# Keys of a cross-attention kernel made as four products of 512 columns and turned, in place of sixteen products of 128 columns

## The chip, the cores and the metric

The kernel runs on the 8 cores of one Trainium2 chip. Each core takes 512 of the 4096 tokens (four cores to a batch) and makes its own keys and values; no core speaks to another. The time is that of the slowest core, in device microseconds. The engines are named TensorE (PE), VectorE (DVE), ScalarE (ACT), GpSimd (POOL) and SyncE (SP), as in the profile.

## The reference, cut to what matters

```python
def reference(x, ctx, mask, W_Q, W_K, W_V, W_O, weight, bias):   # x 2x2048x512, ctx 2x128x512
    q = split_heads(layernorm(x) @ W_Q)        # 16 heads of 32
    k = split_heads(ctx @ W_K)
    v = split_heads(ctx @ W_V)
    scores = where(mask, -inf, q @ k.T / sqrt(32))
    x = x + merge_heads(softmax(scores) @ v) @ W_O
    xd = fp6_round_trip(layernorm(x))          # blocks of 32, a scale each
    wd = fp6_round_trip(weight)
    return x + xd @ wd.T + bias
```

All of it is in fp32. The kernel splits operands in two parts (high and low, each in the rounded format that the trace calls fp32r) where it can, and multiplies high by high, high by low and low by high.

## The kernel before

Each core holds 512 tokens as four tiles of 128 (`TILES`), and 512 features as four chunks of 128 (`KC`). Every engine has its instructions written out in order by hand, and semaphores tie the orders together; no planner moves anything.

*Loads.* SyncE issues all loads in one order (lines 295 to 314): token tile 0, the context, tiles 1 and 2, the first half of the columns of the key weights (`load_keys`, 512 KB), tile 3, the second half, then the query weights in three parts (`wq_in[0]` to `wq_in[2]`), then the weights of the last product, of the values, of the output projection, and the bias.

*Tokens.* For each tile VectorE makes the statistics (line 624) and the variance (lines 615 and 620), GpSimd raises it to the power of -1/2 (line 348), VectorE normalises (`x_norm`, line 631), TensorE turns the tile by four transposes (`xT`, line 871), ScalarE copies the result rounded (`xnT_hi`), and VectorE subtracts that copy from it (`xnT_lo_part`, line 611). The normalisation of tile 2 stands ahead of the statistics of tile 3.

*Keys.* TensorE first reorders and turns the context (line 912), which ScalarE copies to `ctxT`. Then the keys come out already turned (features on partitions): for each chunk `c` of 128 output features, four matmuls with a 128x128 block of key weights as the stationary and `ctxT` as the moving operand, 16 in all of 128 columns each, in plain fp32 (two records each in the trace). The transposes of tiles 2 and 3 stand between the chunks. ScalarE copies the bank to `k2[:, 0]` (semaphore `k_hi`), VectorE subtracts (`k_lo`), GpSimd spreads them over four heads (`diagonal_keys`, line 360, one for each chunk, with the low part of the query weights, `wq_low`, line 355, in between).

*Queries.* The first chunk's product has 12 matmuls of 512 columns (`first_queries`, line 942). Then, for each further chunk, 12 query matmuls (line 952) are mixed with four matmuls of the chunk before (`maxima`, line 970), whose results VectorE reduces to a maximum for each row and head (`row_maxima`, line 705). These use three banks in turn, so a fourth waits for the first one's reduction. VectorE's order there is:

```python
            dve.wait_ge(k_hi, 1)
            lo(k2[:, 1], by_chunk(bank_k), k2[:, 0], k_lo)
            # six small constants: row_pick, same_head, slot_mask, low_rows, neg_low, pick_max
            queries_lo(0)
            w_scales(0)
            for c in range(1, KC):
                row_maxima(c - 1, 0); row_maxima(c - 1, 1)
                queries_lo(c)
                row_maxima(c - 1, 2); row_maxima(c - 1, 3)
                w_scales(c)
```

Behind that come the values (`values`, line 986, four matmuls of 512 columns in fp32 with `ctxT` stationary and the value weights moving), the scores, their exponentials, the weighted values, the projection, and the last product.

## Time and profile before

| | us |
|---|---|
| median of 3 runs (lowest, highest) | 87.07 (86.27, 87.59) |
| the profiled execution | 86.06 |
| its span, slowest core (core 0) | 84.4 |
| spans of the cores 0 to 7 | 84.4, 84.1, 83.8, 83.7, 83.6, 83.5, 84.1, 83.3 |
| busy on core 0: TensorE | 76.5 (91%) |
| VectorE | 63.2 (75%) |
| GpSimd | 45.7 (54%) |
| ScalarE | 37.6 (45%) |

The span runs from the first to the last instruction of a core; the execution's own time has 1.7 us around that of the slowest. Busy shares are averages over stages with different limits. Times within a core are counted from the start of its span.

### The profile page before, as it was taken

To read this page: it belongs to the slowest core of one execution; us is meant where nothing else is said; L and a number is where in the kernel's file an instruction comes from. 1 tells how busy PE (TensorE), PEld (TensorE's weight loads), DVE (VectorE), ACT (ScalarE), POOL (GpSimd) and SP (SyncE) were. 2 spreads that over 40 slices of the span, in tenths; PEclk is the share of its full clock that TensorE was granted. 3 is DMA by queue.
4 is the path that set the end of the run, shared out by engine and by line. 5 is a ranking of instruction groups with operands and counts; after the bars stand their busy time and mean duration, and the time that the engine had idled before them with its cause. 6 is when DMAs were issued, how large, how long until landed. Compare 5 with 4: busy or idle time off the path is not lost.

```text
span 84.4 us, 1436 instructions; the slowest of 8 cores (83.3 to 84.4 us)
## 1 busy us (share of the span) xinstructions
PE 76.5 (91%) x521; PEld 53.0 (63%) x521; DVE 63.2 (75%) x138; ACT 37.6 (45%) x58; POOL 45.7 (54%) x65
## 2 busy tenths in 40 slices
PE   2899957999999998999999997999999989999970
PEld 1457656988676883547373743456888766787760
DVE  2458959698999995995756989953799999706840
ACT  3301322772024149756998785242255366051100
POOL 6502402059993609998054057341017978999920
PEclk9999999999999999999999999999999999999999
DMA  0999989899896100000000000000000000001252
GB/s 9 253 185 261 306 236 355 252 337 318 271 356 70 35 0 0 0 0 0 0 8 0 0 0 8 0 0 0 0 0 4 4 8 0 0 0 73 103 224 98
DMA packets 5305, 7.96 MB, mean 94 GB/s; under 512 B 306, under 2 KB 2610, under 8 KB 5298
## 3 DMA queue, kind: packets, MB, share of 16 engines
q1 hardware_dynamic: 5296, 7.87, 32.7%
q8 instruction: 4, 0.07, 0.3%
q14 instruction: 3, 0.02, 0.1%
q10 hardware_dynamic: 2, 0.00, 0.0%
HBM read 6.82 MB, written 1.05 MB: 93 GB/s over the span
## 4 chain that ended last, share of the span: by engine, by line
PE 52%; DMA 11%; POOL 9%; ACT 8%; DVE 7%; issue 5%; SPq 2%; POOLq 2%; DVEq 0%
DMA x<-in_x 11%; PE scores L878 10%; PE scores L952 9%; PE scores L1001 4%; PE bank L970 4%; PE bank L871 4%; PE scores L942 3%; PE bank L986 3%; POOL xnT_lo L430 3%; PE scores L1100 3%; PE bank L1100 3%; ACT wv_raw L537 3%; PE bank L1032 2%; POOL x L459 2%; PE bank L924 2%
## 5 line engine op out<-in xcount | busy, mean ns | idle before, releaser
L705 DVE TENSOR_REDUCE row_max<-bank 128x4 f32<-128x512 f32 x16 | 9.9, 668 | 0.0
L348 POOL TENSOR_TENSOR rstd<-veps,mhalf 128x1 f32<-128x1 f32 x8 | 4.4, 552 | 8.4 <-DVE veps L620 8.4
L970 PE MATMUL bank<-k_diag,q 128*128 128x512 f32 x16 | 7.7, 490 | 0.0
L397 POOL TENSOR_TENSOR wf_raw<-grid,scl 128x512 f32<-128x512 fp8e4 x4 | 4.2, 1049 | 6.4 <-ACT grid L505 6.4
L386 POOL TENSOR_TENSOR ratio<-wq_raw,rscl 128x512 f32<-128x512 f32 x4 | 4.2, 1052 | 5.7 <-DVE rscl L722 5.7
L430 POOL TENSOR_TENSOR xnT_lo<-xn,xnT_hi 128x512 fp32r<-128x512 f32 x3 | 3.9, 1284 | 6.1 <-DVE xnT_hi L769 3.2
L878 PE MATMUL scores<-wo_hi,xnT_hi 128*128 128x512 f32 x16 | 6.7, 420 | 0.2 <-issue 0.2
L878 PE MATMUL scores<-wo_hi,xnT_lo 128*128 128x512 f32 x16 | 6.3, 394 | 0.0
L878 PE MATMUL scores<-wo_lo,xnT_hi 128*128 128x512 f32 x16 | 6.3, 394 | 0.0
L360 POOL TENSOR_TENSOR k_diag<-k,head_rows 128x512 fp32r<-128x512 f32 x4 | 4.2, 1054 | 3.9 <-ACT k L485 3.9
L885 PE MATMUL bank<-warm_tile 128*128 128x512 bf16 x9 | 4.7, 619 | 1.5 <-DVE warm_tile L634 1.5
L1100 PE MATMUL bank<-wf_hi,k_diag 128*128 128x512 f32 x16 | 5.5, 413 | 0.4 <-ACT k_diag L485 0.3
L1100 PE MATMUL scores<-wf_hi,k_diag 128*128 128x256 f32 (+1 forms) x24 | 5.8, 328 | 0.1
L505 ACT ACTIVATE grid<-ratio 128x512 fp8e4<-128x512 f32 x8 | 5.0, 624 | 1.9 <-POOL ratio L386 1.9
L748 DVE RECIPROCAL ctx_sb<-bank 128x128 f32<-128x128 f32 x4 | 3.8, 958 | 2.0 <-PE bank L1032 2.0
L485 ACT ACTIVATE k_diag<-bank 128x512 fp32r<-128x512 f32 x4 | 2.4, 598 | 6.5 <-PE bank L871 6.5
L459 POOL TENSOR_TENSOR x<-x,bias_rows 128x512 f32<-128x512 f32 x4 | 5.1, 1293 | 0.0
L403 POOL TENSOR_TENSOR wo_lo<-wo_raw,wo_hi 128x512 fp32r<-128x512 f32 x4 | 5.0, 1279 | 0.0
L924 PE MATMUL bank<-ctxT,wk_raw 128*128 128x128 f32 x32 | 4.1, 277 | 0.9 <-DMA wk_raw<-in_L_xattn_W_K 0.9
L397 POOL TENSOR_TENSOR wv_raw<-grid,dscl 128x512 f32<-128x512 fp8e4 x4 | 4.2, 1049 | 1.3 <-ACT grid L505 1.3
L386 POOL TENSOR_TENSOR ratio<-wf_raw,rscl 128x512 f32<-128x512 f32 x4 | 4.2, 1049 | 1.3 <-DVE rscl L722 1.3
L537 ACT ACTIVATE wv_raw<-scores,mask_bias 128x1024 f32<-128x1024 f32 x4 | 4.2, 1110 | 1.3 <-PE scores L1004 1.3
(131 smaller groups left out, 203.6 us busy)
## 6 DMA issues: line engine op xcount, KB each, us to landing
x<-in_x SPq DMA_DIRECT2D x4, 256.0 KB, 5.5
wk_raw<-in_L_xattn_W_K SPq DMA_DIRECT2D x2, 512.0 KB, 9.4
wf_raw<-in_L_ffn_weight SPq DMA_DIRECT2D x1, 1024.0 KB, 12.4
wv_raw<-in_L_xattn_W_V SPq DMA_DIRECT2D x1, 1024.0 KB, 12.1
wo_raw<-in_L_xattn_W_O SPq DMA_DIRECT2D x1, 1024.0 KB, 14.3
out_x<-x SPq DMA_DIRECT2D x3, 256.0 KB, 2.0
wq_raw<-in_L_xattn_W_Q SPq DMA_DIRECT2D x2, 256.0 KB, 9.7
wq_raw<-in_L_xattn_W_Q SPq DMA_DIRECT2D x1, 512.0 KB, 10.0
```

The costliest lines, as they stand in the source:

```text
L386: nc.gpsimd.tensor_tensor(blocks(ratio[:, m % 2, :]), blocks(src), per_block(rscl[:, m, :]), ALU.mult).then_inc(ratio_ready, 1)
L397: nc.gpsimd.tensor_tensor(blocks(dequantised(m)), blocks(grid[:, m % 2, :]), per_block(scl[:, m, :] if m < TILES else dscl[:, m - TILES, : ...
L403: nc.gpsimd.tensor_tensor(wo[1][:, c, :], wo_raw[:, c, :], wo[0][:, c, :].bitcast(F32), ALU.subtract).then_inc(wo_lo, 1)
L430: nc.gpsimd.tensor_tensor(attnT[1][:, c, :], attn[:, c, :], attnT[0][:, c, :].bitcast(F32), ALU.subtract).then_inc(attnT_lo[0], 1)
L459: nc.gpsimd.tensor_tensor(x1[:, i, :], x1[:, i, :], bias_rows[:], ALU.add).then_inc(bias_added, 1)
L537: nc.scalar.activation(probs_by_chunk[c % 2][:, 2 * two:2 * two + 2, :], bank_st[two][:], ACT.Exp, bias=mask_bias[:], scale=SCALE).then_in ...
L705: nc.vector.tensor_reduce(row_max[:, i, c // 2, c % 2:P:DH], bank_mx[n % 3].rearrange("p (h k) -> p h k", k=P), AX_X, ALU.max).then_inc(mx ...
L878: done = nc.tensor.matmul(dst, lhs(a, k), rhs(c, k), start=first and n == 0, stop=last and n == len(terms) - 1)
L924: last = nc.tensor.matmul(bank_k[:, col(c)], wk_raw[:, k, col(c)], ctxT[:, k, :], start=k == 0, stop=k == KC - 1)
L952: last = nc.tensor.matmul(bank_q[c % 2], wq[a][:, k, col(c)], xnT[b][:, k, :], start=k == 0 and n == 0, stop=k == KC - 1 and n == 2)
L970: nc.tensor.matmul(bank_mx[n % 3], q2[:, 0, c, col(i)], k_diag[:, c, :, :].rearrange("p h k -> p (h k)"), start=True, stop=True).then_inc( ...
L1100: done = nc.tensor.matmul(ff[:, columns], xdT[part][i % 2][:, k, :], wf[c][:, k, columns], start=part == 0 and k == 0 and c == 0, stop=par ...
```

## The change

- The key weights are loaded by contraction chunk (four loads of 256 KB, rows of 2 KB) in place of two halves of the columns (512 KB each, rows of 1 KB). The first stands ahead of token tile 3, the other three behind it.
- The keys are four matmuls (`keys(k)`) with a chunk of `ctxT` as the stationary and 512 columns of key weights as the moving operand, summed in one bank. They stand between the transposes of the token tiles: `keys(0)`, tile 2, `keys(1)`, tile 3, `keys(2)`, `keys(3)`. They come out with the keys on partitions.
- ScalarE copies them to `k_rows`, ahead of the second part of the query weights. TensorE turns them by four transposes (`key_rows`) into another bank, between two halves of the first query product, which is now made chunk by chunk (six matmuls on two chunks, then six on the other two). ScalarE's copy to `k2[:, 0]` and VectorE's subtraction read that bank.
- VectorE's statistics of tile 3 now stand ahead of the normalisation of tile 2, and the variance of tile 3 ahead of the low part of tile 0.
- One of the two warm-up matmuls between the transposes of tiles 0 and 1 is left out.
- The wait for the low part of the keys moves from the second of the `maxima` to the first `max_rows`, as the bank is now shared with that.

```diff
@@ -149,6 +150,7 @@
         bank_first = bank[3]
         bank_mask = bank[5]
         bank_mask_col = bank[6]
+        bank_kT = bank[6]
         bank_warm = bank[7]
         bank_pv = bank[4]
         bank_wfT = bank[5]
...
@@ -295,8 +299,8 @@
             def load_tokens(i):
                 sp.dma_start(x1[:, i, :], x_tile[i]).then_inc(x_in[i], 16)
 
-            def load_keys(h):
-                sp.dma_start(wk_raw[:, :, half(h)], by_k(w_k)[:, :, half(h)]).then_inc(wk_in[h], 16)
+            def load_keys(k):
+                sp.dma_start(wk_raw[:, k, :], by_k(w_k)[:, k, :]).then_inc(wk_in[k], 16)
 
             load_tokens(0)
             sp.dma_start(ctx_sb[:], ctx).then_inc(ctx_in, 16)
...
@@ -305,6 +309,8 @@
             load_keys(0)
             load_tokens(3)
             load_keys(1)
+            load_keys(2)
+            load_keys(3)
             for p in range(2):
                 sp.dma_start(wq_raw[:, two(p), half(0)], by_k(w_q)[:, two(p), half(0)]).then_inc(wq_in[p], 16)
             sp.dma_start(wq_raw[:, :, half(1)], by_k(w_q)[:, :, half(1)]).then_inc(wq_in[2], 16)
...
@@ -510,9 +516,11 @@
             for i in range(TILES):
                 xT_hi(i)
             wq_part(0)
+            act.wait_ge(k_full, 1)
+            copy(k_rows[:], bank_k, k_rows_ready)
             wq_part(1)
-            act.wait_ge(k_full, 1)
-            copy(k2[:, 0], by_chunk(bank_k), k_hi)
+            act.wait_ge(kT_full, 1)
+            copy(k2[:, 0], by_chunk(bank_kT), k_hi)
             wq_part(2)
             wq_part(3)
 
...
@@ -657,6 +665,9 @@
             x_stats(2)
             x_norm(1)
             x_variance(2)
+            x_stats(3)
+            x_norm(2)
+            x_variance(3)
 
             def xnT_lo_part(i):
                 dve.wait_ge(xnT_hi, i + 1)
...
@@ -667,17 +678,14 @@
                 lo(wq[1][wq_cut(c)], wq_raw[wq_cut(c)], wq[0][wq_cut(c)], wq_lo[0])
 
             xnT_lo_part(0)
-            x_norm(2)
-            x_stats(3)
-            x_variance(3)
+            x_norm(3)
             xnT_lo_part(1)
-            x_norm(3)
             xnT_lo_part(2)
             xnT_lo_part(3)
             wq_lo_part(0)
             wq_lo_part(1)
             dve.wait_ge(k_hi, 1)
-            lo(k2[:, 1], by_chunk(bank_k), k2[:, 0], k_lo)
+            lo(k2[:, 1], by_chunk(bank_kT), k2[:, 0], k_lo)
             nc.vector.tensor_reduce(row_pick[:], ident[:].rearrange("p (j m) -> p m j", j=HPC)[:, 0:2, :], AX_X,
                                     ALU.add).then_inc(row_pick_ready, 1)
             dve.wait_ge(rows_ready, 1)
...
@@ -911,37 +919,46 @@
             for k in range(KC):
                 last = nc.tensor.matmul(bank_ctx[:, col(k)], ctx_sb[:, col(k)], pick[:], start=True, stop=True)
             last.then_inc(ctxT_full, 1)
+            def keys(k):
+                if k == 0:
+                    pe.wait_ge(ctxT_ready, 1)
+                pe.wait_ge(wk_in[k], 16)
+                return nc.tensor.matmul(bank_k, ctxT[:, k, :], wk_raw[:, k, :], start=k == 0, stop=k == KC - 1)
+
             keep_warm(1, bank_warm)
             xT(0)
-            keep_warm(2, bank_warm)
+            keep_warm(1, bank_warm)
             xT(1)
-            pe.wait_ge(ctxT_ready, 1)
-            for c in range(KC):
-                if c in (1, 2):
-                    xT(c + 1)
-                pe.wait_ge(wk_in[c // 2], 16)
-                for k in range(KC):
-                    last = nc.tensor.matmul(bank_k[:, col(c)], wk_raw[:, k, col(c)], ctxT[:, k, :], start=k == 0,
-                                            stop=k == KC - 1)
+            keys(0)
+            xT(2)
+            keys(1)
+            xT(3)
+            keys(2)
+            last = keys(3)
             last.then_inc(k_full, 1)
 
-            def first_queries():
-
-                for part, (a, b) in enumerate(((0, 0), (1, 0), (0, 1))):
-                    for k in range(KC):
-                        if part == 0:
-                            if k == 0:
-                                pe.wait_ge(xnT_hi, TILES)
-                                pe.wait_ge(xnT_lo, TILES - 1)
-                            if k in (0, 2):
-                                pe.wait_ge(wq_hi, k // 2 + 1)
-                        if part == 1 and k in (0, 2):
-                            pe.wait_ge(wq_lo[0], k // 2 + 1)
-                        if part == 2 and k == 0:
+            def key_rows():
+                pe.wait_ge(k_rows_ready, 1)
+                transpose_chunks(bank_kT, k_rows[:]).then_inc(kT_full, 1)
+
+            def first_queries(h):
+
+                for a, b in ((0, 0), (0, 1), (1, 0)):
+                    for k in (2 * h, 2 * h + 1):
+                        if k == 0 and (a, b) == (0, 0):
+                            pe.wait_ge(xnT_hi, TILES)
+                            pe.wait_ge(xnT_lo, TILES - 1)
+                        if k == 0 and (a, b) == (0, 1):
                             pe.wait_ge(xnT_lo, TILES)
+                        if k == 2 * h and (a, b) == (0, 0):
+                            pe.wait_ge(wq_hi, h + 1)
+                        if k == 2 * h and (a, b) == (1, 0):
+                            pe.wait_ge(wq_lo[0], h + 1)
                         last = nc.tensor.matmul(bank_q[0], wq[a][:, k, col(0)], xnT[b][:, k, :],
-                                                start=part == 0 and k == 0, stop=part == 2 and k == KC - 1)
-                last.then_inc(q_full, 1)
+                                                start=k == 0 and (a, b) == (0, 0),
+                                                stop=k == KC - 1 and (a, b) == (1, 0))
+                if h == 1:
+                    last.then_inc(q_full, 1)
 
             def queries(c, k):
 
...
@@ -961,9 +978,6 @@
                 if i == 0:
                     pe.wait_ge(k_diag_ready, c + 1)
                     pe.wait_ge(q_hi, c + 1)
-                if n == 1:
-
-                    pe.wait_ge(k_lo, 1)
                 if n >= 3:
 
                     pe.wait_ge(mx_ready, n - 2)
...
@@ -974,6 +988,8 @@
             def max_rows(g):
 
                 pe.wait_ge(mx_ready, 2 * TILES * (g + 1))
+                if g == 0:
+                    pe.wait_ge(k_lo, 1)
                 for i in range(TILES):
                     last = nc.tensor.transpose(bank_mt[g][:, col(i)], row_max[:, i, g, :], ident[:])
                 last.then_inc(mt_full, 1)
...
@@ -1103,7 +1119,9 @@
                     done.then_inc(ff_full, 1)
 
 
-            first_queries()
+            first_queries(0)
+            key_rows()
+            first_queries(1)
             for c in range(1, KC):
                 queries(c, 0)
                 queries(c, 1)
```

## Rows read from the trace of the kernel before

**Rows 1.** The chain of waits, 3 to 20 us: start, length (us), what.

```profile
3.12 9.02 DMA x<-in_x
...
13.11 0.16 DVE veps L620
...
13.93 0.56 DVE xn L631
...
14.53 0.66 PE scores L871 x4
15.19 1.79 PE bank L924 x16
16.97 2.81 PE scores L942 x12
```

**Rows 2.** VectorE in order of time, 8 to 34 us; idle before in brackets.

```profile
8.46 0.68 DVE L624 BATCH_NORM_STATS2 stats<-x 128x6 f32<-128x512 f32 x1
9.21 0.55 DVE L631 TENSOR_SCALAR xn<-x,mv,rstd 128x512 f32<-128x512 f32 x1
...
9.88 0.15 DVE L620 TENSOR_SCALAR veps<-mv 128x1 f32<-128x1 f32 x1
...
17.66 0.68 DVE L611 TENSOR_TENSOR k<-bank,k 128x512 fp32r<-128x512 f32 x1
...
20.45 0.69 DVE L611 TENSOR_TENSOR q<-scores,q 128x512 fp32r<-128x512 f32 x1 [0.26 <-ACT q L485]
...
21.77 0.61 DVE L716 TENSOR_SCALAR scl<-amax 128x16 f32<-128x16 f32 x1
...
22.58 1.22 DVE L705 TENSOR_REDUCE row_max<-bank 128x4 f32<-128x512 f32 x2
...
26.23 0.17 DVE L716 TENSOR_SCALAR scl<-amax 128x16 f32<-128x16 f32 x1
...
32.75 0.69 DVE L611 TENSOR_TENSOR q<-scores,q 128x512 fp32r<-128x512 f32 x1 [0.91 <-ACT q L485]
```

**Rows 3.** TensorE's weight loads in order of time, 21 to 28 us.

```profile
23.26 0.19 PEld L970 LDWEIGHTS bank<-k_diag,q 128*128 128x128 f32 x1 [0.42 <-DVE row_max L705]
...
27.29 0.19 PEld L970 LDWEIGHTS bank<-k_diag,q 128*128 128x128 f32 x1 [0.47 <-DVE row_max L705]
```

**Rows 4.** SyncE's loads in order of time: issue, length of the issue.

```profile
2.17 0.43 SPq L296 DMA_DIRECT2D x<-in_x  x1
...
3.67 0.60 SPq L299 DMA_DIRECT2D wk_raw<-in_L_xattn_W_K  x1
...
4.31 1.32 SPq L309 DMA_DIRECT2D wq_raw<-in_L_xattn_W_Q  x1
```

**Rows 5.** From issue to landing, those loads in the same order (last number, us).

```profile
DMA to landing us min/median/max: 5.4/5.5/5.5
...
wk_raw<-in_L_xattn_W_K SPq DMA_DIRECT2D x1, 512.0 KB, 9.9
...
wq_raw<-in_L_xattn_W_Q SPq DMA_DIRECT2D x1, 256.0 KB, 10.1
```

**Rows 6.** The chain of waits, 30 to 37 us.

```profile
30.12 0.45 PE bank L978 x4
...
36.03 0.86 PE bank L986 x2
```

**Rows 7.** ScalarE in order of time, 17 us.

```profile
17.01 0.60 ACT L485 ACTIVATE k<-bank 128x512 fp32r<-128x512 f32 x1 [0.15 <-PE bank L924]
```

**Rows 8.** GpSimd in order of time, 21 us.

```profile
21.05 1.30 POOL L355 TENSOR_TENSOR wq_lo<-wq_raw,wq_hi 128x512 fp32r<-128x512 f32 x1
```

**Rows 9.** Core 6: ScalarE in order of time, 15 to 18 us.

```profile
15.60 1.31 ACT L485 ACTIVATE wq_hi<-wq_raw 128x512 fp32r<-128x512 f32 x2 [0.75 <-DMA wq_raw<-in_L_xattn_W_Q]
16.81 0.58 ACT L485 ACTIVATE k<-bank 128x512 fp32r<-128x512 f32 x1
```

**Rows 10.** The cores: span and mean granted clock.

```profile
core 6: 84.1 us, clock 1.000
```

More of the change, by code:

```diff
@@ L102, in attention_ffn @@
         ctxT = sb("ctxT", [P, KC, P])
+        k_rows = sb("k_rows", [P, D])
         k2 = sb("k2", [P, 2, KC, P], F32R)
@@ L194, in attention_ffn @@
         ctx_in = sem("ctx_in")
-        wk_in = [sem(f"wk_in{i}") for i in range(2)]
+        wk_in = [sem(f"wk_in{i}") for i in range(KC)]
         wv_in = sem("wv_in")
@@ L227, in attention_ffn @@
         k_full = sem("k_full")
+        k_rows_ready = sem("k_rows_ready")
+        kT_full = sem("kT_full")
         k_hi = sem("k_hi")
```

## The prediction

> **What bounds the kernel now.** I began with the chain of waits, for what sets the start of the query stage: up to 12.14 us it is the landing of the fourth token tile [rows 1]. From there it runs through one strip of work: statistics, the reciprocal deviation on GpSimd, the normalisation at 13.93, its four transposes at 14.53, eight of the key matmuls, and the first query product from 16.97 to 19.78. So between 12 and 20 us each tenth taken from that strip moves the queries forward.
>
> Then VectorE in order of time [rows 2]. The reader is to see where idle time stands behind its rows: 0.26 us at 20.45, then none until 0.91 us at 32.75. For twelve microseconds VectorE is never free. TensorE's weight loads tell who follows whom: two of the key maxima waited 0.42 and 0.47 us for a row maximum [rows 3]. From 20.45 on VectorE leads and TensorE follows. The chain names TensorE there because its view folds those short waits into the matmuls.
>
> What starts that VectorE stretch? The subtraction that makes the low half of the keys, at 17.66 [rows 2]: behind it in VectorE's order stand six small constants, the first query's low half, the first filter scales and then every row maximum. It needs the high half of the keys, which ScalarE copies at 17.01 for 0.60 us, done at 17.61 [rows 7]. GpSimd's diagonal keys wait for the same copy. So two things matter after the change: when the first query product ends, and when the key copy ends. I follow both.
>
> **The change part by part.** *The fourth token tile.* It now stands behind 256 KB of key weights, not 512. The third tile, issued at 2.17, landed 5.5 us later at 7.67 and the fourth at 12.14, 4.47 us for 768 KB of queue [rows 1, 4, 5]. Two thirds of that is 2.98 us: landing at about 10.65, 1.5 us sooner. Bounds: nothing, if the slowest of the transfer engines is late for another reason; and 2.2 us, as VectorE isn't free for it before 9.95 (the third variance starts at 9.88 [rows 2]). I take 1.5.
>
> *VectorE's order.* The third normalisation now stands between the fourth tile's statistics and its variance. From rows of tile three [rows 2]: statistics to normalisation 0.75 us (8.46 to 9.21), normalisation to the variance's last step 0.67 (9.21 to 9.88), and from that step to the normalisation 0.82 (13.11 to 13.93 [rows 1]). That is 2.24 us from landing to the fourth normalisation, where it was 1.79. It starts at 10.65 + 0.03 + 2.24 = 12.92, against 13.93: 1.01 sooner. The low half of tile one, moved behind the variance, lies in the time of GpSimd's power; without that cover it would cost 0.6.
>
> *Key products.* A matmul of the new shape is already in the kernel, the values: 0.86 us for each of the four, as two records [rows 6]. Four are 3.44 us against 16 of 128 columns at 0.22 (eight in 1.79 [rows 1]), 3.58. Behind the last transposes two remain, 1.72, in place of 1.79. So the keys' product ends at 12.92 + 0.60 + 0.66 + 1.72 = 15.90, against 16.97: 1.07 sooner. The weights follow: the second half landed at 3.67 + 9.9 = 13.57 [rows 4, 5], the same bytes are complete with the new fourth chunk, and that is wanted at 15.04. The warm matmul taken out lay in waiting time: nothing.
>
> *The turn.* Now the keys have to be copied to rows (0.60 us, as [rows 7]), transposed (four in 0.45, [rows 6]) and copied again (0.60). The transposes stand behind six query matmuls, half of 2.81, 1.40 [rows 1]; that covers the first copy. The high half is done at 15.90 + 1.40 + 0.45 + 0.04 + 0.60 = 18.39. Before, it came 0.64 behind the product; now 2.49. Against 17.61 the key copy is **0.8 us later**, while the first query product ends at 15.90 + 2.81 + 0.45 = 19.16, **0.6 sooner** than 19.78.
>
> *Who waits.* VectorE's queue stands at the low half of the keys until the new copy; all six constants and the first query's low half are behind it. GpSimd stands there too, with diagonal keys and low query weights. Its first diagonal, at most 1.3 us long as [rows 8], is ready by 19.7, and TensorE wants it after six more query matmuls, at 20.56: hidden. ScalarE has one copy more; its last two weight copies, 0.65 each [rows 9], end at 19.7, so the first query's high half is made by 20.3, before VectorE asks (free at 20.45 − 0.26 before, 0.8 later now, 21.0): hidden. The wait on the key's low half before the first transposes of row maxima is met some ten microseconds ahead: nothing.
>
> *How much of 0.8 passes on.* VectorE had 0.26 us of slack at 20.45, so by its queue alone 0.5 to 0.6 would pass. But the first filter scale took 0.61 us where the next took 0.17 [rows 2]: started at 21.77, it ended at 22.38, with GpSimd's low query weights, 21.05 + 1.30 = 22.35 [rows 8]. GpSimd's order starts from the key copy as well, so this end moves with it, and the whole 0.8 passes. The Trainium skill (SBUF — State Buffer, Who interferes with whom) has a rule by which this is no accident: a VectorE instruction in a two-port mode and a GpSimd instruction lock each other out for the length of an instruction. By that rule the sum is 0.8; by the queue alone, 0.55; the two rows agree with the rule, and I take 0.8. From there VectorE has no gap, and the 0.91 at 32.75 doesn't give it back: that wait hangs on maxima that TensorE makes at VectorE's pace.
>
> *The other cores.* Core 0 has the latest token tile, so gains most. Core 6 ends at 84.1 [rows 10] and there ScalarE waited 0.75 us for query weights until 15.60 [rows 9]. Nothing in the change brings them sooner; they still stand behind the same bytes. The first query matmul can't start before that copy is done, near 16.25, and from there 1.40 + 0.45 + 0.64 give 18.74, where its key copy ended at 16.81 + 0.58 = 17.39: 1.35 later. So core 0 comes to 84.4 + 0.8 = 85.2, core 6 to 85.4.
>
> **Sum.** The slowest core is 1.0 us later: 85.4. The profiled execution took 86.06, 1.7 around its span, so 87.1 on that footing. It lies 1.0 under the median of 87.07, and that median moved by the same amount is **88.1 us**, 1.2% slower.
>
> **The rivals.** *The query lead decides* (not slower). If the stage from 20 to 33 us went by TensorE, the first product's 0.6 us would be the result: 86.5. It happens where the key copy ends no later than 17.61: with the fourth tile at VectorE's own bound of 9.95, 0.73 sooner than I have it, the copy comes to 18.39 − 0.73 = 17.66. Or VectorE would have to make up 0.8 us along the way. For it: landing varies between cores. Against it: the two waits [rows 3] and twelve microseconds with no gap.
>
> *Query weights become late.* Two more issues stand ahead of them in SyncE's order, 0.43 to 1.32 us each [rows 4]. They landed at 4.31 + 10.1 = 14.4 on core 0 [rows 5], so the queue was deep and the issue hardly counts; but if landing followed issue by 0.9, core 6's copy would move from 1.35 to 2.2 late: 84.1 + 2.2 = 86.3, 1.9 more than now: 89.0. It decides wherever the first weights land after about 15.0.
>
> *The tile comes no sooner* (the change doesn't do what it says). If one slow transfer engine sets the landing at 12.14, the new VectorE order only costs 0.45 us, and the key copy is 17.61 + 1.85 + 0.45 − 0.07 = 19.84, 2.2 late: 89.3. For it: the half ahead of the tile and the tile landed close together, and the rates between cores differ. Against: fewer bytes ahead have to count for something, and there are now rows of 2 KB where there were 1 KB.
>
> **How the numbers follow.** Forecast 0.65, query lead 0.14, weights late 0.10, tile no sooner 0.11. The range takes in the first three: 86.5 to 89.0, leaving out about 0.15 with what lies beyond their ends. Two per cent is about what a measurement of this kernel can tell from no change, 1.7 us: slower than 88.8 are the two late cases and the upper edge of the forecast, 0.20; faster than 85.3 only an unforeseen part of the query lead, 0.04; the rest 0.76.
>
> **What would show it.** Right: fourth statistics on core 0 near 10.7, normalisation near 12.9, the keys' product done near 15.9, the second key copy done near 18.4, VectorE without a gap from there until a wait for the fourth query's high half, TensorE's first query product done sooner than before and then a longer wait, 1.5 us or more, for the first row maximum. Wrong: VectorE idle between 21 and 31 us, the key copy before 18.0, or a first row maximum that isn't later than 22.58 [rows 2]: the sooner tile would then be worth more than the turn costs. If the stage starts 0.8 late and the end doesn't, something behind 33 us has slack that I took for none.

## The result, and the profile after

The changed kernel takes 87.93 us (median of 22 runs, 86.64 to 91.11); the kernel before took 86.50 beside it (22 runs, 85.52 to 88.66). The ratio is **1.016** [1.0131, 1.0189]: 1.6% slower, where 87.07 to 88.1 had been forecast, 1.2%. Times here are medians of all executions, while ratios and their 95% intervals go by those outside the chip's second, slower state, so the two can differ by some tenths of a per cent or more. The profiled execution took 89.07. In it core 1 ran at half the clock for some microseconds and core 2 made its first key product slowly; they are left out of the comparison of cores and come back at the end.

The cores of the changed kernel, span and mean granted clock:

```profile
core 0: 84.6 us, clock 1.000
...
core 6: 85.5 us, clock 1.000
```

Core 6 is the slowest of those left: 85.5, where [rows 10] have 84.1. Core 0 went from 84.4 to 84.6 only.

VectorE on core 0 of the changed kernel, in order of time (start, length, line, operation; idle before in brackets), the rows that answer to [rows 2]:

```profile
10.17 0.68 DVE L632 BATCH_NORM_STATS2 stats<-x 128x6 f32<-128x512 f32 x1
...
12.40 0.55 DVE L639 TENSOR_SCALAR xn<-x,mv,rstd 128x512 f32<-128x512 f32 x1
...
17.88 0.69 DVE L619 TENSOR_TENSOR k<-bank,k 128x512 fp32r<-128x512 f32 x1 [0.62 <-ACT k L491]
...
18.57 0.55 DVE L692 CAST same_head<-head_rows 128x128 fp32r<-128x128 f32 x1
...
19.41 1.01 DVE L701 CAST pick_max<-row_pick 128x256 fp32r<-128x256 f32 x1
20.35 0.68 DVE L619 TENSOR_TENSOR q<-scores,q 128x512 fp32r<-128x512 f32 x1
...
21.65 0.95 DVE L724 TENSOR_SCALAR scl<-amax 128x16 f32<-128x16 f32 x1
...
22.80 1.22 DVE L713 TENSOR_REDUCE row_max<-bank 128x4 f32<-128x512 f32 x2
...
32.97 0.69 DVE L619 TENSOR_TENSOR q<-scores,q 128x512 fp32r<-128x512 f32 x1 [0.91 <-ACT q L491]
```

The fourth statistics start 2.00 us sooner than the chain's landing allowed before (12.17 there), the fourth normalisation 1.53 sooner, and still the low half of the keys starts 0.22 later, because VectorE now waits for the copy of the keys. The 0.26 of idle time at the first query's low half is gone; the next idle time is 0.91 at 32.97, exactly that of before, 0.22 later.

TensorE on core 0 of the changed kernel, in order of time, rows that answer to [rows 1, 3]:

```profile
10.52 1.02 PE L926 MATMUL bank<-wk_raw,ctxT 128*128 128x512 f32 x2
...
13.50 1.88 PE L926 MATMUL bank<-wk_raw,ctxT 128*128 128x512 f32 x4
...
16.61 0.60 PE L879 MATMUL bank<-ident,k_rows 128*128 128x128 f32 x4
...
17.98 0.63 PE L957 MATMUL scores<-xnT_hi,wq_lo 128*128 128x512 f32 x2
...
23.49 0.50 PE L984 MATMUL bank<-k_diag,q 128*128 128x512 f32 x1 [1.38 <-DVE row_max L713]
```

The keys' product is done at 15.38 (16.97 before), the first query product at 18.61 (19.78 before), 1.17 sooner. Then the fourth key maximum waits 1.38 us for VectorE's first row maximum, where [rows 3] show 0.42: TensorE's lead is spent there.

ScalarE on core 0 of the changed kernel, in order of time, the copy that answers to [rows 7]:

```profile
17.25 0.60 ACT L491 ACTIVATE k<-bank 128x512 fp32r<-128x512 f32 x1 [0.72 <-PE bank L879]
```

The key copy ends 2.47 us behind the keys' product (17.85 against 15.38), before 0.64. That is the turn, and it is between 2.46 and 2.48 on the six cores that don't wait for query weights.

The chain of waits on core 6 of the changed kernel (start, length, what):

```profile
11.28 1.53 PE bank L926 x2
...
14.54 1.72 PE bank L926 x4
16.26 1.40 PE scores L957 x6
17.67 0.45 PE bank L879 x4
...
18.14 0.61 ACT k L491
...
18.77 0.69 DVE k L619
...
20.39 0.93 DVE pick_max L701
...
22.55 0.95 DVE scl L724
...
23.69 0.64 DVE row_max L713
...
24.38 0.50 PE bank L984
```

The reader is to see that the chain no longer stays on TensorE after the keys, as it did in [rows 1]. It goes through the turn and then through VectorE's whole queue, constants included, to the first row maximum.

All six cores, from the same views (us within the core, before > after):

| core | fourth statistics | keys' product done | key copy done | first row maximum | fourth query's low half | span |
|---|---|---|---|---|---|---|
| 0 | 12.17 > 10.17 | 16.97 > 15.38 | 17.61 > 17.85 | 22.58 > 22.80 | 32.75 > 32.97 | 84.4 > 84.6 |
| 3 | 11.20 > 9.85 | 16.00 > 15.06 | 16.64 > 18.03 | 21.61 > 22.98 | 31.78 > 33.14 | 83.7 > 84.7 |
| 4 | 11.12 > 10.03 | 15.92 > 15.10 | 16.56 > 17.56 | 21.53 > 22.51 | 31.69 > 32.66 | 83.6 > 84.3 |
| 5 | 11.05 > 9.76 | 15.85 > 14.98 | 16.48 > 17.44 | 21.45 > 22.39 | 31.62 > 32.55 | 83.5 > 84.2 |
| 6 | 11.19 > 10.31 | 16.00 > 16.26 | 17.39 > 18.74 | 22.36 > 23.69 | 32.52 > 33.84 | 84.1 > 85.5 |
| 7 | 11.05 > 10.26 | 15.85 > 15.32 | 16.48 > 18.17 | 21.46 > 23.12 | 31.62 > 33.28 | 83.3 > 85.0 |

What the key copy loses, the fourth query's low half loses too, to within 0.04 us on every core. From the key copy to that row it is 15.1 us before and after.

### The profile page after: what moved, and what is told of

Same layout as the page of the kernel before. It is cut to its first block, busy times and chain, and to the rows that moved or that the text cites. A ratio compares the mean times of both kernels' runs of the same rounds, so it can differ in the third digit from the quotient of the medians.

```text
span 87.4 us, 1398 instructions; the slowest of 8 cores (84.2 to 87.4 us)
## 1 busy us (share of the span) xinstructions
PE 77.7 (89%) x500; PEld 51.5 (59%) x500; DVE 62.9 (72%) x138; ACT 38.1 (44%) x59; POOL 45.7 (52%) x65
## 4 chain that ended last, share of the span: by engine, by line
PE 49%; DVE 12%; DMA 10%; POOL 8%; ACT 8%; issue 5%; SPq 2%; POOLq 2%; DVEq 0%
DMA wk_raw<-in_L_xattn_W_K 10%; PE scores L886 10%; PE bank L926 6%; PE scores L969 6%; PE scores L1017 4%; PE bank L879 4%; PE bank L1002 3%; PE bank L984 3%; POOL xnT_lo L436 3%; PE scores L1116 2%; PE bank L1116 2%; ACT wv_raw L545 2%; PE bank L1048 2%; POOL x L465 2%; PE scores L957 2%
## 5 line engine op out<-in xcount | busy, mean ns | idle before, releaser
L926 PE MATMUL bank<-wk_raw,ctxT 128*128 128x512 f32 x8 | 5.3, 773 | 1.8 <-DMA wk_raw<-in_L_xattn_W_K 1.8
L984 PEld LDWEIGHTS bank<-k_diag,q 128*128 128x128 f32 x16 | 3.0, 188 | 4.3 <-DVE row_max L713 2.6
L893 PE MATMUL bank<-warm_tile 128*128 128x512 bf16 x8 | 4.1, 589 | 1.5 <-DVE warm_tile L642 1.5
L491 ACT ACTIVATE xnT_hi<-scores 128x512 fp32r<-128x512 f32 x4 | 2.4, 598 | 6.4 <-PE scores L879 6.4
L632 DVE BATCH_NORM_STATS2 stats<-x 128x6 f32<-128x512 f32 x4 | 2.8, 692 | 3.0 <-DMA x<-in_x 3.0
```

Of the source, the lines that this page charges most:

```text
L491: nc.scalar.activation(dst, src, ACT.Copy, scale=scale).then_inc(ready, 1)
L926: return nc.tensor.matmul(bank_k, ctxT[:, k, :], wk_raw[:, k, :], start=k == 0, stop=k == KC - 1)
L984: nc.tensor.matmul(bank_mx[n % 3], q2[:, 0, c, col(i)], k_diag[:, c, :, :].rearrange("p h k -> p (h k)"), start=True, stop=True).then_inc( ...
```

## The experiments

The theory: the turn makes the key copy late, VectorE's queue starts from the key copy, and what it starts late is lost. The main rival: the stage goes by the first query product, and the loss comes from elsewhere (the clock, the order of loads, one more copy on ScalarE). Each ratio is against the kernel before, run beside it on the same chip.

**The turn ahead of the first query product**

```diff
-            first_queries(0)
             key_rows()
+            first_queries(0)
             first_queries(1)
```

> The changed kernel with the four transposes ahead of the whole first query product, not in its middle. Theory (the key copy sets the stage through VectorE's order): the second key copy ends about 0.5 us sooner after the keys' product (0.66 for the first copy, 0.45, 0.04, 0.60 and a share of the weight copy that stands between, where it was 2.49), so the first row maximum comes 0.5 sooner and the kernel gains that on the changed one: about 1.010 of the kernel before, where the changed kernel is 1.016. Rival 1 (TensorE's query lead decides): the first query product ends 0.7 later, as TensorE waits for the first copy, and the kernel loses that: about 1.024. Rival 2 (the loss is TensorE's clock ahead of 13 us): no difference from the changed kernel, 1.016.

Measured: 86.78 us, 1.0133 [1.0059, 1.0207]. By the ratio alone it isn't told apart from the changed kernel. By its cores it is: their median span over all executions is 84.0, where the changed kernel has 84.8. In the rows the key copy comes 1.98 us behind the product, not 2.47, and on core 5, whose fourth statistics start at 9.80 (9.76 in the changed kernel), the key copy is done at 16.99, the first row maximum starts at 21.95, the fourth query's low half at 32.12, and the span is 83.7: 0.45, 0.44, 0.43 and 0.5 sooner than in the changed kernel, although its query product now ends 0.96 later (19.16 for 18.20). That goes against the query product as the bound.

**The turn behind the whole first query product**

```diff
             first_queries(0)
-            key_rows()
             first_queries(1)
+            key_rows()
```

> The changed kernel with the four transposes behind the whole first query product. Theory: the key copy comes 1.40 us later (six more query matmuls ahead of it), no slack takes any of it, and the kernel is 1.4 us slower than the changed one: about 1.032 of the kernel before. Rival 1 (TensorE's query lead decides): the first query product ends 0.45 sooner, and the kernel gains up to that: about 1.011. Rival 2 (clock ahead of 13 us): 1.016.

Measured: 89.37 us, 1.0384 [1.0307, 1.0461]; the key copy comes 3.95 us behind the product. VectorE on core 4 of that kernel, in order of time:

```profile
19.03 0.69 DVE L619 TENSOR_TENSOR k<-bank,k 128x512 fp32r<-128x512 f32 x1 [2.09 <-ACT k L491]
...
23.93 1.22 DVE L713 TENSOR_REDUCE row_max<-bank 128x4 f32<-128x512 f32 x2
```

VectorE waits 2.09 us for the key copy, and the first row maximum follows the copy by 4.93 as ever (19.00 to 23.93). The query product is as soon as it can be here, and the kernel is the slowest of the three: the dose goes with the key copy, 1.98, 2.47, 3.95 behind the product for 1.0133, 1.016, 1.0384.

**The six constants ahead of the key copy**

```diff
             wq_lo_part(0)
-            wq_lo_part(1)
-            dve.wait_ge(k_hi, 1)
-            lo(k2[:, 1], by_chunk(bank_kT), k2[:, 0], k_lo)
             nc.vector.tensor_reduce(row_pick[:], ...
...
+            wq_lo_part(1)
+            dve.wait_ge(k_hi, 1)
+            lo(k2[:, 1], by_chunk(bank_kT), k2[:, 0], k_lo)
```

> The changed kernel with VectorE's six small constants moved from behind the wait for the key copy to behind the low half of the first query weights, where VectorE has 0.86 and 0.62 us of idle time. Theory by the queue alone: the first query's low half moves up by the time from the key's low half to it, at most 1.9 us, but ScalarE makes its high half only 1.75 us behind the key copy, so 0.7 us are gained, and the kernel comes to about 1.008 of before. Theory with GpSimd's hold on the filter scale: the scale still has to wait for one of GpSimd's instructions to end, so the gain lies between 0.2 and 1.3 us by which of them it meets: 1.001 to 1.014. Rival 1 (TensorE's query lead decides): no difference, 1.016. Rival 2 (clock): 1.016.

Measured: 86.45 us, 1.0007 [0.9956, 1.0059]: by the ratio the loss is gone, with the turn left where it was. The median of all ten executions still lies 0.43 above that of the kernel before (86.02), so a small rest isn't excluded. VectorE on core 1 of that kernel, in order of time:

```profile
15.29 0.22 DVE L689 CAST same_head<-head_rows 128x128 fp32r<-128x128 f32 x1
...
15.81 0.28 DVE L698 CAST pick_max<-row_pick 128x256 fp32r<-128x256 f32 x1
...
17.56 0.69 DVE L619 TENSOR_TENSOR k<-bank,k 128x512 fp32r<-128x512 f32 x1 [0.62 <-ACT k L491]
19.08 0.69 DVE L619 TENSOR_TENSOR q<-scores,q 128x512 fp32r<-128x512 f32 x1 [0.83 <-ACT q L491]
...
20.40 0.58 DVE L723 TENSOR_SCALAR scl<-amax 128x16 f32<-128x16 f32 x1
...
21.19 1.22 DVE L712 TENSOR_REDUCE row_max<-bank 128x4 f32<-128x512 f32 x2
...
31.72 0.69 DVE L619 TENSOR_TENSOR q<-scores,q 128x512 fp32r<-128x512 f32 x1 [0.90 <-ACT q L491]
```

From the key copy (17.53) to the first row maximum it is 3.66 us in place of 4.95. Now VectorE does wait for the query product, 0.83 us. The two casts take 0.22 and 0.28 here and 0.55 and 1.01 in the changed kernel (0.54 and 1.01 in the kernel before): here GpSimd stands idle, waiting for the key copy, and there it works on diagonal keys and low query weights. So where the change left them, the constants held VectorE for longer than their own work.

That is not the whole gain. The first query's low half comes 1.55 behind the key copy here (17.53 to 19.08) and 2.49 on core 5 of the changed kernel (17.44 to 19.93): that is 0.94 gained, but at the first row maximum it is 1.29. GpSimd on core 1 of this kernel, in order of time:

```profile
19.91 1.04 POOL L366 TENSOR_TENSOR k_diag<-k,head_rows 128x512 fp32r<-128x512 f32 x1
20.91 1.28 POOL L361 TENSOR_TENSOR wq_lo<-wq_raw,wq_hi 128x512 fp32r<-128x512 f32 x1
```

The first filter scale (20.40) ends at 20.98, 0.03 behind the first of these two. On core 5 of the changed kernel it ends at 22.19, behind the second (22.15). It now comes ahead of one GpSimd instruction, and the gain is about the length of that one. Of the two theories put down for this run it is the one with GpSimd's hold on the scale that fits. The order of loads and the extra copy on ScalarE are still those of the changed kernel here, so by themselves they are not the loss.

**The warm matmul put back**

```diff
             xT(0)
-            keep_warm(1, bank_warm)
+            keep_warm(2, bank_warm)
             xT(1)
```

> The changed kernel with the second warm-up matmul between the transposes of tiles 0 and 1 put back, and nothing else. Theory (key copy): no difference from the changed kernel, 1.016 of before within its interval. Rival 2 (the loss is TensorE's clock ahead of 13 us, where the first key matmul took 1.92 us on core 2 and 1.02 on core 0): the slow first key matmul is seen on fewer cores, and up to 0.9 us of the loss goes on the slowest core: about 1.006.

Measured: 87.62 us, 1.0188 [1.012, 1.0256], the changed kernel's ratio. The matmul left out is no part of the loss. Core 2 still ended its keys' product at 16.41, where the others had 15.05 to 15.59.

**The old keys with the tile sooner**

```diff
             load_tokens(2)
-            load_keys(0)
             load_tokens(3)
+            load_keys(0)
             load_keys(1)
```

with the changed kernel's VectorE order of tile 3.

> The kernel before with only the sooner tile: token tile 3 is loaded ahead of both halves of the key weights, and VectorE's statistics of tile 3 stand where the changed kernel has them. Keys as before, 16 products of 128 columns, no turn. Theory (the loss is the turn, the sooner tile a gain): the keys' product ends 0.4 us sooner on most cores and up to 1.4 on those where the tile came late, the key copy still 0.64 behind it, so the kernel is faster than before: about 0.990 (0.984 to 0.996). Rival (the loads and VectorE's order are the loss): as slow as the changed kernel, 1.010 to 1.016.

Measured: 90.95 us, 1.0588 [1.0469, 1.0706], and not to be read as the edit's price. Stretches of core 6 of that kernel (us, busy time of PE, PEld, DVE, ACT and POOL, granted clock, DMA share, GB/s):

```profile
12.00:16.00 4.00, 4.00 (x37) 4.00 (x37) 3.19 (x6) 2.23 (x4) 0.25 (x1) 1.00 1.08 375
16.00:20.00 4.00, 4.00 (x18) 3.23 (x18) 3.71 (x10) 2.24 (x4) 3.24 (x3) 0.95 1.01 315
20.00:24.00 4.00, 4.00 (x17) 3.34 (x16) 3.62 (x8) 0.60 (x1) 4.00 (x9) 0.81 0.95 270
```

The granted clock is 1.00 up to 16 us, 0.95 in the stretch behind it, and 0.81 from 20 to 24; all eight cores of this execution have a mean of 0.85. TensorE was busy through the stretches before. In the runs where a core kept 1.00, its span was about 83.5, as before.

**The same kernel on another chip**

> The kernel before with the sooner tile alone, once more, as the first look had the granted clock near 0.81 from 19 us to the end on all or half of the cores in each run, so that its time says little of the edit. Theory: where the clock is 1.00 the spans are 0.1 to 0.9 us under those of the kernel before, about 0.994. Rival for the clock: the edit itself brings it (TensorE without a pause from 11 to 30 us), then it is there again in most runs and the kernel is 1.05 again.

Measured: five runs, 86.12 to 91.15, median 87.93, and no ratio: in two of the five, two cores had a clock near 0.85, and in the profiled one core 1 had 0.98. Cores with a clock of 1.00 had spans of about 83.55. On core 4 the fourth statistics came at 9.85, but the first key product only at 11.36 (10.67 before, core 4): with the tile ahead, the weights land later, and the keys' product is done at 16.04 (15.92 before). The forecast of 0.994 isn't borne out. Inconclusive in time; the rows say that the sooner tile alone gains next to nothing.

**Old keys, tile sooner, constants ahead**

```diff
             xnT_lo_part(2)
-            xnT_lo_part(3)
-            wq_lo_part(0)
-            wq_lo_part(1)
-            dve.wait_ge(k_hi, 1)
-            lo(k2[:, 1], by_chunk(bank_k), k2[:, 0], k_lo)
             nc.vector.tensor_reduce(row_pick[:], ...
```

with these five lines put behind the constants, on the kernel above.

> The kernel before with the sooner tile, and the six constants ahead of the low half of token tile 3. Theory: the constants are worth nothing with the old keys, as the query product's end sets the first query's low half; where the clock is 1.00, as the sooner tile alone, about 0.994. Rival (the constants' place is a loss of its own): another 1 us, 0.983. If the clock falls to 0.81 as with the sooner tile alone, 1.05.

Measured: 86.79 us, 1.0002 [0.9951, 1.0054]. The sooner tile is worth nothing that can be measured with the old keys.

**The kernel before with the constants ahead**

The same diff on the kernel before.

> The kernel before with VectorE's six small constants moved from behind the wait for the key copy into the 0.78 us in which VectorE waits for ScalarE ahead of the low half of token tile 3. Control for the changed kernel with the constants ahead, which gained 1.5% on the changed one. Theory (the constants cost only where the key copy comes late): before, the key copy came just as VectorE was free for it, and the first query's low half waits for the first query product in any case (0.26 us of idle time at 20.45), so nothing is gained: 1.000 (0.996 to 1.003). Rival (the constants' place is a loss of its own, in any version): the same 1.5% here, 0.985.

Measured: 85.87 us, 1.0001 [0.9962, 1.0041]. The control: before, the constants lay in VectorE's wait for the first query product. Moved away, they leave a wait of 2.09 us there (core 2: low half of the keys at 16.54, first query's low half at 19.32). So the constants cost nothing by themselves; they cost once the key copy is late. The first filter scale, too, ends with the same GpSimd instruction in both: at 21.19 here, 0.03 behind the low query weights, and at 21.25 before (core 5), also 0.03 behind them.

**The tile behind two chunks of key weights**

```diff
             load_keys(0)
-            load_tokens(3)
             load_keys(1)
+            load_tokens(3)
             load_keys(2)
```

on the changed kernel.

> The changed kernel with two chunks of the key weights (512 KB, as before) ahead of token tile 3 in place of one. Theory (each tenth on the way from the tile to the key copy moves the end): the tile lands 0.7 to 1.5 us later, VectorE takes its statistics at about 11.1 where it took them near 10.1, and the kernel is about 0.9 us slower than the changed one: 1.026 of before. Rival (the tile's landing is hidden behind the key weights): 1.016, as the changed kernel.

Measured: 88.82 us, 1.0319 [1.0194, 1.0444]. The median core hardly moved (span 85.0 over all executions, against 84.8); where the tile came late in the profiled one, core 2 with the fourth statistics at 11.83, the span was 86.1. The direction is that of the theory, that the sooner tile pays part of the turn; the size isn't settled.

**Turn first and constants ahead**

The first diff on the kernel with the constants ahead.

> The changed kernel with the constants ahead and the four transposes ahead of the first query product. With the constants behind the key copy, the transposes moved forward were a gain (1.013 against 1.016 to 1.019 of the changed kernel; the cores' spans 0.7 us shorter). Theory: with the constants out of its way VectorE waits for the first query product, no longer for the key copy (0.83 us of idle time there), so the same move now costs what it delays that product, 0.4 to 0.6 us: about 1.006 against the 1.001 of the constants ahead alone. Rival (the key copy still sets the stage): another 0.5 us gained, 0.995.

Measured: 87.17 us, 1.0064 [1.0011, 1.0116]. The interval overlaps that of the constants alone ahead, but in the rows what gained now costs. VectorE on core 1 of that kernel, in order of time:

```profile
17.11 0.69 DVE L619 TENSOR_TENSOR k<-bank,k 128x512 fp32r<-128x512 f32 x1
19.92 0.69 DVE L619 TENSOR_TENSOR q<-scores,q 128x512 fp32r<-128x512 f32 x1 [2.12 <-ACT q L491]
```

The key copy is 0.45 us sooner than with the constants alone ahead (17.08 against 17.53), and the first query's low half 0.84 later (19.08 there): with the constants gone from its queue, VectorE waits for the query product, and the turn ahead of that product delays it. The filter scale comes behind the low query weights again (it ends at 21.78, they at 21.75). Both paths are there; which of them is last depends on what stands between the key copy and the first query's low half.

**Old keys, everything moved**

```diff
             wq_lo_part(0)
-            wq_lo_part(1)
...
+            wq_lo_part(1)
+            dve.wait_ge(k_hi, 1)
...
             queries_lo(0)
-            w_scales(0)
...
+                if c == 1:
+                    w_scales(0)
```

on the old keys with the tile sooner; the constants stand between the two low parts of the query weights, the first filter scales behind two row maxima.

> The kernel before with the sooner tile, VectorE's six constants ahead of the wait for the key copy, and the first filter scales behind the first two row maxima. Theory: the sooner tile gives 0.9 us, and the first row maximum then follows the first maxima on TensorE (12 + 6 query matmuls behind the keys' product, near 20.0 where it was 22.6), of which the scales moved give 1.5 back later in VectorE's order: another 1.0 to 1.3. About 0.976 of before. Rival 1 (TensorE's query lead decides): as the kernel with the sooner tile alone, about 0.990.

Measured: 88.2 us, 1.0267 [1.0147, 1.0387]. A miss. VectorE on core 3 of that kernel, in order of time:

```profile
16.79 1.53 DVE L611 TENSOR_TENSOR wq_lo<-wq_raw,wq_hi 128x512 fp32r<-128x512 f32 x1
18.24 0.68 DVE L611 TENSOR_TENSOR k<-bank,k 128x512 fp32r<-128x512 f32 x1
20.72 0.69 DVE L611 TENSOR_TENSOR q<-scores,q 128x512 fp32r<-128x512 f32 x1 [1.79 <-ACT q L485]
```

The second low part of the query weights, 0.69 us elsewhere, took 1.53: the key copy is done at 16.55, GpSimd starts its diagonal at 16.69 for 1.08, and VectorE's work, pushed behind the constants, meets it. The first query product waits for that part, and everything behind it.

**Turned keys, everything moved**

```diff
-            wq_part(3)
...
+            queries_hi(0)
+            wq_part(3)
...
-            w_scales(0)
...
+                if c == 1:
+                    w_scales(0)
```

on the changed kernel with the constants ahead.

> The changed kernel with the six constants ahead, the first filter scales behind the first two row maxima, and ScalarE's copy of the first query ahead of its last weight copy. Theory: the key copy still ends 2.49 us behind the keys' product, but VectorE's way from it to the first row maximum is no longer 4.95 us; that maximum follows TensorE, near 20.3. The constants ahead alone gave 1.001; this gives another 0.5 to 1.0 us: about 0.992. If the old keys keep a lead of the turn's 0.45 us over it, the turn costs TensorE's time alone; if they are equal, the key copy costs nothing once VectorE's order doesn't wait on it.

Measured: 87.28 us, 1.0157 [1.0061, 1.0252]. A miss. VectorE on core 4 of that kernel, in order of time:

```profile
18.95 0.69 DVE L620 TENSOR_TENSOR q<-scores,q 128x512 fp32r<-128x512 f32 x1 [0.70 <-ACT q L491]
20.03 0.69 DVE L713 TENSOR_REDUCE row_max<-bank 128x4 f32<-128x512 f32 x1 [0.38 <-PE bank L985]
20.89 0.69 DVE L713 TENSOR_REDUCE row_max<-bank 128x4 f32<-128x512 f32 x1 [0.17 <-PE bank L985]
...
22.20 1.04 DVE L724 TENSOR_SCALAR scl<-amax 128x16 f32<-128x16 f32 x1
...
32.41 0.69 DVE L620 TENSOR_TENSOR q<-scores,q 128x512 fp32r<-128x512 f32 x1 [0.91 <-ACT q L491]
```

The first row maximum starts 1.16 us sooner than with the constants alone ahead (20.03 against 21.19), and the stage ends 0.69 later (32.41 against 31.72). VectorE got gaps of 0.38 and 0.17 at the row maxima and a filter scale of 1.04. An earlier first maximum is worth nothing if VectorE then stands idle or is held behind it.

**What they say together.** One core of each kernel, its fourth statistics between 9.76 and 9.88 (11.05 in the two kernels whose load order is that of before):

| kernel | key copy done | first query's low half | first row maximum | fourth query's low half | span |
|---|---|---|---|---|---|
| before, core 5 | 16.48 | 19.32 | 21.45 | 31.62 | 83.5 |
| before, constants ahead, core 2 | 16.49 | 19.32 | 21.40 | 31.61 | 83.2 |
| old keys, tile sooner, constants ahead, core 3 | 16.29 | 19.13 | 21.20 | 31.44 | 83.2 |
| changed, core 5 | 17.44 | 19.93 | 22.39 | 32.55 | 84.2 |
| turn first, core 5 | 16.99 | 19.83 | 21.95 | 32.12 | 83.7 |
| turn last, core 5 | 19.01 | 21.50 | 23.94 | 34.11 | 85.7 |
| constants ahead, core 1 | 17.53 | 19.08 | 21.19 | 31.72 | 83.4 |
| turn first, constants ahead, core 1 | 17.08 | 19.92 | 21.99 | 32.22 | 84.0 |
| turned keys, everything moved, core 4 | 17.53 | 18.95 | 20.03 | 32.41 | 84.2 |

The span follows the fourth query's low half within 0.3 us in all nine (51.6 to 51.9 between them). No kernel here beats the one before; three equal it.

The cores of all executions say the same without a choice of core. Their median span is 84.8 in the changed kernel, 84.0 with the turn first, 86.05 with the turn last and 83.65 with the constants ahead; in the kernel before, run beside the experiments on three chips, it is 83.55 to 83.6. So the usual core loses 1.2 us by the change. The time goes by the slowest core and loses 1.43 (86.50 to 87.93), so some of the loss lies in single late cores; why they are late is shown for one execution only (cores 1, 2 and 6 below).

## Why the prediction was right, point by point

*What bounds the stage.* Right. What hangs on the key copy decides, VectorE's queue and GpSimd's: the copy's shift goes through to within 0.04 us on all six cores, it moves by dose (turn first, turn last), and by the ratio the loss goes away when VectorE's queue behind the copy is made shorter.

*The turn.* Right in size: 2.49 us predicted from the product to the copy's end, 2.47 measured.

*The fourth tile.* Mis-sized on core 0. I took the landing at 10.65 and the statistics at 10.68; they started at 10.17, right behind the third variance (10.10), so VectorE, not the transfer, was their bound there: the early end of my bounds (2.0 us sooner than 12.17), not the middle. The keys' product was done at 15.38 for 15.90, and the key copy was 0.24 late for 0.8. By the marks I had set, a key copy before 18.0 was to speak for the sooner tile paying for the turn; on core 0 that mark was met (17.85) and the tile paid for most of it, but the first row maximum was still 0.22 late (22.80). The other cores lost more than core 0, 0.93 to 1.66, since their tile had come sooner before: 1.1 to 1.35 us gained at the statistics on cores 3 to 5, 0.8 to 0.95 of it left at the keys' product, and the turn takes 1.83 more than the old copy. Cores 3 and 7 waited for query weights besides, and core 6 had a slow first key product (both below).

*How much passes on.* Right: all of it, 0.22 of 0.24 on core 0. The reason I gave can be checked: the first filter scale took 0.95 us and ended at 22.60. GpSimd on core 0 of the changed kernel, in order of time, the row that answers to [rows 8]:

```profile
21.29 1.27 POOL L361 TENSOR_TENSOR wq_lo<-wq_raw,wq_hi 128x512 fp32r<-128x512 f32 x1
```

It ends at 22.56. So the scale began with VectorE's slack used up, 0.12 sooner than before, and was held until GpSimd was done, whose own order starts from the key copy. On core 5 the queue alone passes 0.61 of 0.96 (the first query's low half at 19.93 for 19.32), and behind the held scale it is 0.94. The Trainium skill (SBUF — State Buffer, Who interferes with whom) has it that a VectorE instruction that uses the ports shared with GpSimd and a GpSimd instruction lock each other out for a whole instruction; the two casts of the constants, the low part of 1.53 us and the scales of 0.95 and 1.04 agree with that.

*Core 6.* The number was right (18.74 for the key copy, 85.5 for 85.4) and its reason was wrong. I had its query weights late. They weren't: no wait for them stands there. Its keys' product was done at 16.26, 0.26 later than before, because the first key product took 1.73 us in place of 1.02 on core 0. Two misses that cancelled: that this number came out is luck.

*Query weights late*, a rival at 0.10, came in part: cores 3 and 7 waited 0.57 and 0.46 us for them, and their key copies came 2.97 and 2.85 behind the product. It set no end.

*The query lead decides*: fell, but for a reason that is narrower than I gave. TensorE's lead was 1.17 us on core 0, not 0.6, and it was worth nothing because VectorE was held by the constants. Where they are out of the way it does count, and then the changed kernel equals the one before.

*The tile comes no sooner*: fell, the statistics are 0.8 to 2.0 us sooner on all six cores.

*What would show it.* The wait of TensorE for the first row maximum was 1.38 us on all six cores, where 1.5 or more was asked. The sum: 85.4 predicted for the slowest core, 85.5 measured on the slowest of the six; the median 88.1 against 87.93. That the last two lie so close is in part luck: the forecast was 1.0 us on a median of 87.07, and the measured loss is 1.43 on 86.50. As the slowest core I had put core 6 at 1.35 later and core 0 at 0.8; core 0 lost 0.2, and the usual core 1.2.

## What to carry to other kernels

When an operand that an engine's queue waits for is made later, look up what stands in that queue between the wait and the work that decides, and move what doesn't need the operand ahead of the wait: here it was worth the 1.6% of the ratio, and nothing in the kernel where another wait covered the same work. A lead on the engine that follows is worth nothing until the one that leads is free to take it, and after that the other path is the last one, so an edit can change its sign (the turn ahead of the query product did). Price a small instruction by what runs beside it: a cast of 0.28 us stood at 1.01 beside GpSimd, and what a move of such work gains goes in steps of the other engine's instructions (1.29 us here, for 0.94 by the queue).

## What the runs showed that was not expected

The clock on core 1 of the changed kernel. Stretches of one microsecond, columns as above:

```profile
10.00:11.00 1.00, 0.09 (x1) 0.00 (x0) 0.00 (x0) 0.60 (x1) 0.28 (x1) 1.00 1.06 337
11.00:12.00 1.00, 0.13 (x1) 0.16 (x2) 0.00 (x0) 0.00 (x0) 0.00 (x0) 1.00 0.94 190
12.00:13.00 1.00, 1.00 (x2) 0.22 (x2) 0.59 (x1) 0.00 (x0) 0.00 (x0) 0.50 0.70 247
...
15.00:16.00 1.00, 1.00 (x4) 0.35 (x3) 1.00 (x3) 0.35 (x1) 0.00 (x0) 0.79 0.96 228
16.00:17.00 1.00, 1.00 (x6) 0.65 (x5) 0.23 (x1) 0.54 (x2) 0.00 (x0) 1.00 1.03 328
```

TensorE stood 1.78 us waiting for the first key weights, busy 0.09 and 0.13 of two microseconds, and the granted clock was 0.50 from 12 us, its lower level of 1.2 GHz, until in the stretch from 15 to 16 it went back to the upper one of 2.4. The first key product took 1.93 us there. The late first chunk of weights so cost twice here, by the wait and by the clock behind it. It need not: on core 1 of the kernel before with the constants ahead TensorE waited 1.85 us for its key weights, and the clock stayed at 1.00.

Cores 2 and 6 took 1.92 and 1.73 us for the same product with a granted clock of 1.00 in those stretches. They were slow already before it: the four transposes ahead took 1.11 and 1.12 there, the warm matmul 0.63, where core 0 has 0.66 and 0.38, and where core 1 has 1.11 for four transposes at 0.50. So by its durations TensorE still worked as at the lower level on these two cores, and the column doesn't show it. The kernel before has this too (core 1: transposes of 1.06, the first eight key matmuls 1.55, for 0.65 and 1.13 on core 2), so the change didn't bring it. When TensorE came up to the faster durations differs from core to core; why is open, and a warm matmul more did not remove it on core 2.

The clock of 0.81, with the old keys and the tile sooner, is between the two levels. Means near 0.85 came on four to eight cores in all four runs on one chip, on two cores in two of five on another, on two cores in one of ten with the constants moved as well, on two cores in one of the eight runs of the kernel before beside the first, and on four cores in one of the four runs of the changed kernel with the warm matmul put back; so it isn't tied to the old keys or to the tile, and what brings it is open too.
